# Two of twenty early expert items computed outside the attention, and an edge softmax with two full scans

## The edit

Of the 20 items of early experts 18 stay beside the attention; the number of pieces to a block is still 18, so that the last block has none. The pieces of item 18 are issued in the finish and those of item 19 in the gates: on VectorE behind the other work of the block, on ScalarE behind the two exponentials of the finish and behind the square root of the gates. The wait for the last DMA of the results moves to the end of the gates. `edge_softmax` scans forward, then backward over the result of the forward scan; the carried value is brought in by 32 scalar_tensor_tensor instructions of 128 elements with masks (`run_masks`) that `project_relation` makes by 8 scans of 128 elements. The branches for a softmax with loops (`own`) go; this kernel's call did not use them.

```diff
@@ class ExpertsBeside, __init__ @@
         self.pieces = self.tiles // 4 * self.experts * self.PIECES
+        self.inside = self.pieces - 2 * self.PIECES
+        self.in_finish = range(self.inside, self.inside + self.PIECES)
+        self.in_gates = range(self.inside + self.PIECES, self.pieces)
@@ fused_attention @@
-        if beside is not None:
-            beside.open(nc, s, f"{name}_beside")
...
-            return range(min(k * per_block + a, beside.pieces), min(k * per_block + b, beside.pieces))
+            return range(min(k * per_block + a, beside.inside), min(k * per_block + b, beside.inside))
...
-                if beside is not None:
-                    beside.all_sent(sp)
@@ graph_attention @@
+        if beside is not None:
+            beside.open(nc, s, f"{name}_beside")
         fused_attention(nc, c, g, f"{name}_a", table, node_parts, H, HC, agg, tables, beside=beside, aside=aside, marks=marks)
...
                     join_heads(v, step, first)
+                if beside is not None:
+                    for p in beside.in_finish:
+                        beside.vector(v, p)
+
+            if beside is not None:
+                @block.tensor
+                def _(pe):
+                    for p in beside.in_finish:
+                        beside.tensor(pe, p)
 
             @block.scalar
             def _(act):
                 act.wait_ge(asked, 1)
                 for t in (share, own):
                     nc.scalar.activation(t[:, :, :], t[:, :, :], ACT.Exp).then_inc(exped, 1)
+                if beside is not None:
+                    for p in beside.in_finish:
+                        beside.scalar(act, p)
...
+                if beside is not None:
+                    for p in beside.in_finish:
+                        beside.sync(sp, p)
@@ top_two_gates @@
                 step.link(nc.vector.tensor_tensor(gate[:, :, :], picks[:, 0, :, :], picks[:, 1, :, :], ALU.add))
+                for p in beside.in_gates:
+                    beside.vector(v, p)
+
+            @block.tensor
+            def _(pe):
+                for p in beside.in_gates:
+                    beside.tensor(pe, p)
+
+            @block.sync
+            def _(sp):
+                for p in beside.in_gates:
+                    beside.sync(sp, p)
+                beside.all_sent(sp)
 
             @block.scalar
             def _(act):
                 take_root(nc, act, var, rstd, asked, rooted)
+                for p in beside.in_gates:
+                    beside.scalar(act, p)
                 act.wait_ge(gap_ready, 1)
                 nc.scalar.activation(p2, gap, ACT.Exp).then_inc(gap_exp, 1)
@@ project_relation @@
+            for q in range(4):
+                for side, resets_of in enumerate((g.reset_fwd, g.reset_bwd)):
+                    a = (slice(None), slice(None, None, -1)) if side else (slice(None), slice(None))
+                    step.mark(nc.vector.tensor_tensor_scan(g.run_masks[:, side, q, :][a], resets_of[:, q, :][a],
+                                                           resets_of[:, q, :][a], 0.0, ALU.min, ALU.min))
+            v.wait_ge(dve, step.n)
             split_parts(step, relation[:, :], [relation_parts[:, k, :] for k in range(PARTS)], relation[:, :])
@@ edge_softmax @@
+                for side, (source, edge) in enumerate(((g.reset_fwd, 0), (g.reset_bwd, P - 1))):
+                    for h in range(H):
+                        step.mark(nc.vector.tensor_copy(resets[:, side, h, :, :], source[:, :, :]))
...
                 v.wait_ge(copied, len(groups))
-                set_reset(g.reset_bwd, P - 1)
-                scan(bwd_f, True)
-                set_reset(g.reset_fwd, 0)
-                scan(fwd_f, False)
+                step.link(nc.vector.tensor_tensor_scan(fwd_f, fwd_reset, val_f, NEG, ALU.add, ALU.max))
+                step.link(nc.vector.tensor_tensor_scan(most_f[:, ::-1], bwd_reset[:, ::-1], fwd_f[:, ::-1], NEG,
+                                                       ALU.add, ALU.max))
                 v.sem_inc(tails, 1)
...
-                with_carry(fwd_f, 0, g.reset_fwd, 0, False)
-                set_reset(g.reset_bwd, P - 1)
-                with_carry(bwd_f, 1, g.reset_bwd, P - 1, True)
-                step.link(nc.vector.tensor_tensor(fwd_f, fwd_f, bwd_f, ALU.max))
...
+                for side in range(2):
+                    for h in range(H):
+                        for q in range(4):
+                            step.mark(nc.vector.scalar_tensor_tensor(
+                                most[:, h, q, :], g.run_masks[:, side, q, :], carry[:, side, q, h:h + 1], most[:, h, q, :],
+                                ALU.add, ALU.max))
+                    v.wait_ge(dve, step.n)
+                nc.vector.tensor_tensor(val_f, val_f, most_f, ALU.subtract).then_inc(shifted, 1)
```

More of the change, by code:

```diff
@@ L1175, in split_parts, with edge_softmax @@
             step.link(nc.vector.tensor_tensor(rest, left, parts[k], ALU.subtract))
-def edge_softmax(nc, c, g, name, heads, store, own, scale, room=None):
+def edge_softmax(nc, c, g, name, heads, store, scale):
     CP, CH, H = g.cp, g.chunks, heads
     W = store.shape[2]
-    assert W == (2 * H if own else H) + 1
+    assert W == H + 1
     with ExitStack() as s:
@@ L1196, in edge_softmax @@
         val = sb("val", [CP, H, 4, P])
[L1197 to L1206, removed]
+        fwd = sb("fwd", [CP, H, 4, P])
+        most = sb("most", [CP, H, 4, P])
+        resets = sb("resets", [CP, 2, H, 4, P])
         link = sb("link", [CP, 2, 4])
@@ L1212, in edge_softmax @@
         carry = sb("carry", [CP, 2, 4, H])
-        kept = sb("kept", [CP, H, 4])
-        into = sb("into", [CP, H, 4])
         ps = s.enter_context(nc.psum_tensor(f"{name}_ps", [P, 8, 512], F32))
@@ L1227, in edge_softmax @@
         stored = sem("stored")
-        groups = [(0, h) for h in range(H)] + ([(1, h) for h in range(H)] if own else [])
+        groups = [(0, h) for h in range(H)]
         with nc.Block() as block:
@@ L1232, in _ @@
                 step = Steps(nc, v, dve)
[L1233 to L1237, removed]
+                nc.vector.tensor_scalar(store[:, :, 0:H], store[:, :, 0:H], scale, None, ALU.mult).then_inc(scored, 1)
                 nc.vector.tensor_reduce(link[:, 0, :], g.reset_fwd[:, :, :], AX.X, ALU.min)
@@ L1242, in _ @@
                 step.link(nc.vector.memset(state[:, :, :], NEG))
-                v.wait_ge(copied, len(groups))
[L1244 to L1268, removed]
@@ L1270, in _ @@
-                set_reset(g.reset_bwd, P - 1)
-                scan(bwd_f, True)
-                set_reset(g.reset_fwd, 0)
-                scan(fwd_f, False)
+                for side, (source, edge) in enumerate(((g.reset_fwd, 0), (g.reset_bwd, P - 1))):
+                    for h in range(H):
+                        step.mark(nc.vector.tensor_copy(resets[:, side, h, :, :], source[:, :, :]))
+                v.wait_ge(dve, step.n)
+                step.mark(nc.vector.memset(resets[:, 0, :, :, 0:1], NEG))
@@ new lines, in _ @@
+                step.mark(nc.vector.memset(resets[:, 1, :, :, P - 1:P], NEG))
+                v.wait_ge(dve, step.n)
+                val_f, fwd_f, most_f = (a[:, :, :, :].rearrange("p h g l -> p (h g l)") for a in (val, fwd, most))
+                fwd_reset, bwd_reset = (resets[:, side, :, :, :].rearrange("p h g l -> p (h g l)") for side in range(2))
+                v.wait_ge(copied, len(groups))
+                step.link(nc.vector.tensor_tensor_scan(fwd_f, fwd_reset, val_f, NEG, ALU.add, ALU.max))
@@ L1277, in _ @@
                 for side in range(2):
-                    nc.vector.tensor_copy(ends[:, side, :], ps[0:H, side, 0:CH])
-                    step.link(nc.vector.tensor_copy(linkT[:, side, :], ps[0:H, 2 + side, 0:CH]))
-                step.link(nc.vector.tensor_tensor_scan(state[:, 0, 1:], linkT[:, 0, :], ends[:, 0, :], NEG,
+                    step.mark(nc.vector.tensor_copy(ends[:, side, :], ps[0:H, side, 0:CH]))
+                    step.mark(nc.vector.tensor_copy(linkT[:, side, :], ps[0:H, 2 + side, 0:CH]))
+                v.wait_ge(dve, step.n)
+                step.mark(nc.vector.tensor_tensor_scan(state[:, 0, 1:], linkT[:, 0, :], ends[:, 0, :], NEG,
                                                        ALU.add, ALU.max))
-                step.link(nc.vector.tensor_tensor_scan(state[:, 1, 0:CH][:, ::-1], linkT[:, 1, ::-1],
+                step.mark(nc.vector.tensor_tensor_scan(state[:, 1, 0:CH][:, ::-1], linkT[:, 1, ::-1],
                                                        ends[:, 1, ::-1], NEG, ALU.add, ALU.max))
+                v.wait_ge(dve, step.n)
                 v.sem_inc(stated, 1)
@@ L1286, in _ @@
                 for side in range(2):
-                    step.link(nc.vector.tensor_copy(carry[:, side, :, :],
+                    step.mark(nc.vector.tensor_copy(carry[:, side, :, :],
```

(23 more changed lines are left out.)

## What the kernel has to compute

```python
# L0_ffn: the gates come from a graph attention over 32768 edges and the loops (4 heads)
h = (x_flat @ W_gat).reshape(M, HEADS, NUM_EXPERTS)
e = leaky_relu(a_src[src] + a_dst[dst], 0.2)
ee = exp(e - segment_max(e, dst)[dst])
agg = segment_sum(h[src] * (ee / denom[dst])[:, :, None], dst) + b_gat
scores = layernorm(agg, ln_gamma, ln_beta).reshape(M, HEADS, 4).mean(1)
topk_s, topk_i = top_k(scores, 2);  w = softmax(topk_s)
for ei in range(4):                       # does not need the gates until g
    g = where(topk_i == ei, w, 0.0).sum(-1)
    hh = gelu(x @ W1[ei] + b1[ei])        # 256 -> 512
    out = out + g[..., None] * (hh @ W2[ei] + b2[ei])   # 512 -> 256

# L1_gnn: relational attention, 4 heads
scores = einsum('ehd,ehd->eh', Q[dst], K[src] + 0.2 * rel[:, None, :]) / D ** 0.5
seg_max = segment_max(scores, dst)        # segments: edges with the same dst
ex = exp(scores - seg_max[dst])
```

## Where the time went without the edit

| | |
|---|---|
| time, median of 3 runs | 3649.16 us (3646.95 to 3651.25) |
| the profiled execution's own time | 3654.86 us |
| its span | 3653.0 us |
| busy, share of the span | PE 69%, PEld 44%, DVE 61%, ACT 35%, POOL 47% |
| mean granted TensorE clock | 0.798 of full speed |

### Its profile

The page is one execution under the profiler, slowest core; times in us unless marked ns, Lnnn a source line. Parts: engine busy times, 40 slices in busy tenths (PEclk is TensorE's granted clock), DMA queues, the critical chain, the costliest instruction groups (busy, mean ns, idle before and its releaser), DMA issues. The chain is left out here.

```text
span 3653.0 us, 50098 instructions
## 1 busy us (share of the span) xinstructions
PE 2534.5 (69%) x11473; PEld 1622.8 (44%) x11474; DVE 2218.2 (61%) x6246; ACT 1279.9 (35%) x3283; POOL 1732.9 (47%) x1896
## 2 busy tenths in 40 slices
PE   0455566533665652799975878888827877999998
PEld 0333344332433431566653543333315657565556
DVE  5567777757775647244435768888778878233233
ACT  0233334323554553355542210000018964323323
POOL 1277777407777760477720167777717850000000
PEclk9778778766887886699986975555559988999999
DMA  2655665414445551312241169999936764000001
GB/s 76 135 147 156 156 158 154 91 49 135 133 130 119 135 113 61 65 32 33 57 42 46 61 245 354 352 352 354 352 98 197 226 191 119 1 1 0 0 0 35
DMA packets 377324, 471.45 MB, mean 129 GB/s; under 512 B 99408, under 2 KB 315622, under 8 KB 377022
## 3 DMA queue, kind: packets, MB, share of 16 engines
q0 software_dynamic: 82944, 223.79, 23.5%
q1 hardware_dynamic: 267768, 222.00, 20.1%
q10 hardware_dynamic: 26438, 23.66, 2.0%
HBM read 373.50 MB, written 95.79 MB: 128 GB/s over the span
## 5 line engine op out<-in xcount | busy, mean ns | idle before, releaser
L2514 POOL DMA_INDIRECT c_a_rows<-table,g_src_col x832 | 810.5, 974 | 351.7 <-issue 235.9
L2641 PE MATMUL c_a_psA<-c_a_rows,c_a_onehot 128*128 128x273 f32 (+1 forms) x1664 | 521.1, 449 | 100.9 <-ACT c_a_rows L2573 72.8
L1099 POOL DMA_INDIRECT r_a_rows<-table,r_a_slot x416 | 394.9, 949 | 128.2 <-issue 102.4
L2403 DVE TENSOR_TENSOR c_agg<-c_agg,c_a_psA 128x273 f32 (+1 forms) x832 | 356.2, 428 | 121.4 <-PE c_a_psA L2641 85.4
L2641 PEld LDWEIGHTS c_a_psA<-c_a_rows,c_a_onehot 128*128 128x128 f32 x1664 | 320.9, 213 | 225.1 <-ACT c_a_rows L2573 124.6
L1129 PE MATMUL r_a_psE<-r_query_parts,r_a_onehotT 128*128 x1248 | 342.0, 412 | 103.3 <-DVE r_store L1064 92.1
L2514 POOL DMA_INDIRECT t_a_rows<-table,g_src_col x288 | 273.3, 949 | 228.3 <-POOLq L2754 140.8
L2563 ACT ACTIVATE c_a_onehot<-iota,g_lane_col 128x128 f32<-128x128 f32 x832 | 265.7, 390 | 307.6 <-PE c_a_psA L2641 284.0
L3596 DVE SCALAR_TENSOR_TENSOR xs<-l_e_psY,l_gate,xs 128x256 f32 (+1 forms) x200 | 83.5, 477 | 345.6 <-PE l_e_psY L3536 345.3
L3557 ACT ACTIVATE l_e_hidden<-l_e_psH,l_bias,l_scale 128x512 f32<-128x512 f32 (+1 forms) x224 | 162.8, 732 | 360.5 <-PE l_e_psH L3524 360.1
L1413 POOL TENSOR_TENSOR r_c_rows<-r_c_rows,r_store 128x256 f32<-128x256 f32 x312 | 202.4, 677 | 120.7 <-DMA r_c_rows<-spill 119.8
(11 more groups left out here) (607 smaller groups left out, 4593.6 us busy)
## 6 DMA issues: line engine op xcount, KB each, us to landing
spill<-r_a_rows SPq DMA_DIRECT2D x104, 512.0 KB
r_c_rows<-spill SPq DMA_DIRECT2D x104, 512.0 KB, 4.9
c_a_lanes<-g_lane_rows SPq DMA_DIRECT2D x104, 128.0 KB, 4.0
c_a_rows<-table,g_src_col POOLq DMA_INDIRECT x832
g_marks<-c_a_onehotT SPq DMA_DIRECT2D x104, 128.0 KB, 3.5
c_a_onehotT<-g_marks SPq DMA_DIRECT2D x104, 128.0 KB, 2.3
r_a_onehotT<-g_marks ACTq DMA_DIRECT2D x104, 128.0 KB
t_a_lanes<-g_lane_rows SPq DMA_DIRECT2D x72, 128.0 KB, 3.0
```

The source lines that it names most:

```text
L1099: nc.gpsimd.indirect_dma_start(out=rows[:, b, k, :], out_offset=None, in_=table[:, :], in_offset=bass.IndirectOffsetOnAxis(ap=slot[:, b, k ...
L2403: nc.vector.tensor_tensor(place, place, psA[:, n % BANKS, 0:RW], ALU.add).then_inc(added, 1)
L2514: nc.gpsimd.indirect_dma_start(out=rows[:, q % RQ, k, 0:width + H], out_offset=None, in_=table[:, :], in_offset=bass.IndirectOffsetOnAxis( ...
L2641: nc.tensor.matmul(psA[:, n % BANKS, 0:RW], onehot[:, q % RING, k, :], rows[:, q % RQ, k, :], start=True, stop=True).then_inc(summed, 1)
```

## Measured

The kernel needs nearly the same time, 0.22% less.

| | before | after |
|---|---|---|
| median of the runs taken side by side | 3647.74 us (12 runs) | 3639.73 us (12 runs) |
| ratio, 95% interval | | 0.9978 (0.9969 to 0.9986) |
| profiled execution, own time / span | 3654.86 / 3653.0 us | 3642.46 / 3640.6 us |

The account below looks back on a forecast made before the run. Three stretches, each a serial chain, were taken to decide. Last block -9, finish +5, gates +5, cold matmuls +2, warm start -2 gave +1; edge_softmax about -5; in all -4, 3645 us, range 3636 to 3655.

Parts of the forecast that it names:

- The gain among the quads: Attention's last block: taking 13 pieces, 24 us of TensorE, from among its eight quads gives back 2 us, perhaps nothing.
- the one-hot: Last block's quads without pieces: it adds about 0.35 us to the 3.54 us that a quad takes at half clock.
- The gain in the softmax's gaps: Last block's softmax: without three pieces, 5.45 us ahead of the score transposes and a 2.24 us DMA wait with its 0.69 go.
- What finish and gates give back: Finish and gates: each moved item is a serial chain that ends about 5 us later than the old end.
- cold matmuls add 2 us: Moved expert items: some matmuls run on a cold clock and add 2 us.
- the experts start on a warm clock, minus 2 us: Start of the experts, after the gates: TensorE's clock is already warm, which saves 2 us.
- The edge softmax: edge_softmax: 15 us leave the chain, masked steps and mask scans add some, hidden preparation and fewer waits give 2; about -5.
- the 32 masked steps: edge_softmax: 32 steps at 0.28 to 0.37 us each bring 9 to 12 us.
- the mask scans: Before edge_softmax: eight scans that make the masks take 3 us.

## Review

### Why the kernel is 8 us faster, and where the prediction held

The cause of the gain is the edge softmax. Its stretch fell from 51.9 to 43.3 us, the masks it needs cost 1.5 us before the gathering, and with this part of the change alone the kernel took 0.9975 of the time of before (0.9963 to 0.9987), as much as with both. Moving the two expert items nets nothing: with the move alone it took 0.9994 (0.9985 to 1.0002).

- **The gain among the quads is small.** The prediction said that 13 pieces of expert work, 24 us of TensorE, would give back about 2 us among the eight quads of the attention's last block, since a quad without pieces takes 3.54 us plus 0.35 for its one-hot. Measured: 3.58 us a quad, 3.4 us in all. The mechanism was right. Its size was off because the one-hot adds only 0.05 us and not 0.35: with the matmuls that expand it, it fits into the time that TensorE waited anyway. (A slip in its sum worked the other way: 1.05 + 0.25 + 1.6 x 1.8 is 4.2, not 4.3; measured were 4.05.) What holds the quad is the round trip between TensorE and VectorE at a granted clock of 0.50. With one piece in each of the eight quads the clock rose to 1.00, a quad took 2.79 us, and the eight quads 25.8 us against 29.0 without pieces and 32.4 with 13.
- **The gain in the softmax's gaps.** Predicted 9 us for the block in all, which leaves about 7 for the three pieces in the gaps of its softmax; measured 7.4 there, 10.8 for the block. With only these three pieces moved the softmax fell from 15.5 to 8.6 us.
- **What finish and gates give back.** Predicted 5 us each. Measured 4.6 and 5.6, but only the first for the reason given. In the finish that was the item's chain behind the exponentials: with the two items computed but their results neither added nor waited for, the finish was still 3.4 us longer than before. In the gates the same kernel was only 1.5 us longer, so there the chain was not the path, and that the size came out near is luck. What ends last there is the way of the results: VectorE adds only behind its own work, 15.1 us into the gates, waits 2.24 us for the DMA that empties the one buffer, adds again, and the block waits for the second DMA. The prediction had the last DMA in it, but neither that order nor the wait between the additions. With only three pieces moved to the finish, where TensorE was done early, that way alone cost 3.9 us. The Trainium skill, in "DMA: Bandwidth & Descriptors", section "Anatomy of one DMA — SWDGE (gpsimd) path", puts a fixed cost of about 2 us on a transfer, mostly the receipt of the write, and the time of the bytes on top; for the 256 KB here that is an estimate of 2.6 us. This transfer was issued by SyncE and not on the gpsimd path, and the trace's 2.24 us holds both.
- **A step that failed: cold matmuls add 2 us.** They cost nothing in time. In the finish the first two pieces did take 6.18 us against 3.70 for the next two, but they ended 0.6 us before ScalarE, busy until then with the exponentials and a table load, could take them. In the gates the same two took 3.67 us, at full clock.
- **A step that failed: the experts start on a warm clock, minus 2 us.** They start 0.2 us better. TensorE was at 1.00 through the gates, then idle for 4.46 us behind the results, and the first 4.4 us of the experts had a granted clock of 0.61. With the results left out the pause was 0.32 us, the clock stayed at 1.00, and the start took 20.7 us instead of 22.4. The prediction had not asked what TensorE does between its last piece and the end of the block. The Trainium skill, "TensorE: Matmul & The Clock Gate", section "HAM oscillation — how this bites in real kernels", describes matmul bursts with DMA waits between them, each of which starts at the lower clock again. The trace agrees at this place. These two missed steps, plus 2 and minus 2, cancelled each other, which is luck.
- **The edge softmax.** Predicted minus 5, measured minus 7.1 (8.6 less 1.5). The minus 5 takes the lowest of the prediction's own prices for the 32 masked steps (9 to 12 us); with 12 its terms add up to minus 2. The steps took 0.27 us each, 8.6 in all. The term that was mis-sized is the mask scans: 3 us were allowed, and of the 3.5 us that they last, 2.0 fell into a time when VectorE had waited anyway (its wait ahead of the first slot copy went from 2.5 to 0.5 us). From the start of the first long scan to that of the final subtraction VectorE took 25.9 us instead of 33.9, and the first scan started 0.6 us sooner. How much each part of the new softmax (fewer scans, masked steps, copies made ahead) gives is read from these traces; no run took them apart.

The sum was 4 us short (-4 against -7.8): 1.8 in the last block, 2 in the cold matmuls, 2.1 in the softmax, less 1.8 for the warm clock that did not come and 0.3 for finish, gates and the attention's tail. The measured time lies inside the range of 3636 to 3655 us, but the kernel became 0.22% faster, just past the 0.2% within which the prediction saw the largest chance (0.48).

What stays open: the kernel with one piece a quad measured 0.9983 (0.9971 to 0.9995) and its stretches fell by 8.8 us, which the interval holds; that its gain adds to that of the softmax was not run. Nor was a second buffer for the results, or an addition placed earlier among VectorE's own work in the gates.

### What to carry to other kernels

Work moved off a full engine is worth what the chain beneath it lets through, and a TensorE with too little to do may stay at the low clock, so that taking out all of the filler gains less than taking out part of it (29.0 against 25.8 us here). Work moved into idle time is not free at its end: follow its result to the barrier, through each addition, buffer and DMA. Stretches between fixed instructions tell effects that are lost where runs spread over 11 to 14 us, but not where the clock changes within them: the same code took 32.4 us in one trace and 34.5 in another when the clock rose one quad later, while the stretches at a steady clock agreed within 0.4 us.

### What the runs showed of the hardware

- A TensorE that was busy for 18.5 of the 29.0 us of the quads, with waits of 1.14 us between bursts, stayed at a granted clock of 0.50 through the stretch; with one piece a quad and no waits it had 0.74 in the 5 us that hold the second quad's start and 1.00 in the next 5.
- A pause of TensorE of 4.46 us was followed by a granted clock of 0.61 over the next 4.4 us; with a pause of 0.32 us at the same place the clock stayed at 1.00.
- A scan of 2048 f32 elements in each partition took 4.42 us against 2.29 for a tensor_tensor of the same size; 32 scalar_tensor_tensor of 128 elements issued without waits took 0.27 us each from start to start, while each in the trace lasts 0.35 on average.
